# Group norm, 2:4 sparse 3x3 convolution and residual: the two fp16 snapshots of a quad are subtracted on VectorE and injected by one matmul

**Profiler page.** One profiled execution on the slowest core, in us unless ns is written; L12 is line 12 of the kernel. 1 busy time (PEld: TensorE's weight loads), 2 busy tenths in 40 slices (PEclk: granted clock), 3 DMA queues, 4 the chain that ended last, 5 costly groups with the idle time before them and its releaser, 6 DMA issues.

```text
span 1969.6 us, 28133 instructions
## 1 busy us (share of the span) xinstructions
PE 1880.1 (95%) x9983; PEld 979.7 (50%) x9983; DVE 1734.9 (88%) x1774; ACT 1389.6 (71%) x1684; POOL 135.0 (7%) x247
## 2 busy tenths in 40 slices
PE   0499999999999999999999999999999999999998
PEld 0245555555555555555555555555555555555554
DVE  7999898989989899898988989899898989989871
ACT  4677777777777777777777777777777777775542
POOL 4000000000000000000000000000000000000000
PEclk9799999999999999999999999999999999999999
DMA  8656566665666666666666666566566666654421
GB/s 254 173 176 197 180 198 195 194 198 182 204 188 190 192 182 196 191 199 196 189 191 189 199 196 194 185 188 200 175 205 184 195 196 191 195 166 140 141 75 75
DMA packets 173001, 362.15 MB, mean 184 GB/s; under 512 B 72032, under 2 KB 144096, under 8 KB 172896
## 3 DMA queue, kind: packets, MB, share of 16 engines
q1 hardware_dynamic: 140640, 155.00, 31.9%
q0 software_dynamic: 32256, 205.54, 28.4%
HBM read 232.03 MB, written 128.45 MB: 183 GB/s over the span
## 4 chain that ended last, share of the span: by engine, by line
PE 94%; DVE 3%; DMA 1%; issue 1%; ACT 0%; SPq 0%; POOL 0%; DVEq 0%; ACTq 0%; POOLq 0%
PE banks L798 89%; PE banks L853 2%; PE banks L855 2%; DMA mask_c<-mask_dram 1%; DVE parts L548 1%; DMA xs<-x 0%; DVE mask_b L629 0%; SPq L270 0%; DVE z L638 0%; DVE x L644 0%; PE banks L784 0%; ACT xb L396 0%; DVE tmp L612 0%; DVE part_stat L552 0%; DVE tmp L613 0%
## 5 line engine op out<-in xcount | busy, mean ns | idle before, releaser
L798 PE MATMUL banks<-x,w_hi 128*128 128x444 f16 (+3 forms) x4032 | 834.2, 352 | 0.0
L798 PE MATMUL banks<-v,w_sum 128*128 128x444 f16 (+1 forms) x2688 | 583.3, 353 | 32.9 <-issue 29.4
L798 PEld LDWEIGHTS banks<-x,w_hi 128*128 128x128 f16 x4032 | 395.4, 98 | 367.5 <-issue 2.4
L457 ACT ACTIVATE junk<-xs,shift 128x1792 f16<-128x1792 f32 x214 | 380.6, 1779 | 44.3 <-DVE shift L534 37.2
L798 PEld LDWEIGHTS banks<-v,w_sum 128*128 128x128 f16 x2688 | 262.9, 99 | 275.9 <-issue 33.3
L431 ACT ACTIVATE xs<-banks,w_pow 128x448 f32<-128x448 f32 x224 | 139.9, 624 | 297.2 <-PE banks L855 297.2
L798 PE MATMUL banks<-v,w_lo 128*128 128x444 f16 (+1 forms) x1344 | 327.7, 353 | 2.8 <-ACT m L419 2.8
L798 PE MATMUL banks<-v,w_hi 128*128 128x444 f16 (+1 forms) x1344 | 328.2, 353 | 0.0
L644 DVE SCALAR_TENSOR_TENSOR x<-z,params,x 128x1792 f16<-128x1792 f32 x112 | 233.3, 2083 | 99.9 <-ACT x L404 99.9
L413 ACT ACTIVATE m<-banks 128x448 f16<-128x448 f32 x224 | 121.7, 543 | 183.1 <-PE banks L798 183.1
L638 DVE SCALAR_TENSOR_TENSOR z<-xs,params,mask_c 128x1792 f32<-128x1792 f32 x112 | 232.9, 2080 | 3.8 <-DMA mask_c<-mask_dram 3.8
(11 more groups left out here) (86 smaller groups left out, 1258.1 us busy)
## 6 DMA issues: line engine op xcount, KB each, us to landing
xs<-x POOLq DMA_DIRECT2D x112, 896.0 KB, 4.9
out<-xs POOLq DMA_DIRECT2D x112, 896.0 KB, 3.8
xb<-x SPq DMA_DIRECT2D x444, 224.0 KB, 4.4
mask_dram<-mask_b SPq DMA_DIRECT2D x112, 224.0 KB, 3.2
mask_c<-mask_dram SPq DMA_DIRECT2D x112, 224.0 KB, 4.6
xs<-x SPq DMA_DIRECT2D x4, 224.0 KB, 7.5
v<-weight SPq DMA_DIRECT2D x1, 576.0 KB, 3.6
inject_s<-inject SPq DMA_DIRECT2D x1, 64.0 KB, 9.4
```

Source lines behind the costliest of these rows:

```text
L457: nc.scalar.activation(junk[:, :], xs[:, p, pix(k)], ACT.Square if square else ACT.Identity, bias=shift[:, 0:1], scale=1.0, accum_out=sums ...
L798: return nc.tensor.matmul(dst[:, :, u:v], w, src[:, :, u + dx:v + dx], start=start, stop=stop, skip_group_check=True)
```

**Starting point.**

| | before |
|---|---|
| median of 3 runs | 1968.21 us |
| profiled execution, its time and its span | 1971.12 us, 1969.6 us |
| TensorE matmul busy | 1880.1 us (95%), 9983 instructions |
| VectorE busy | 1734.9 us (88%), 1774 instructions |
| ScalarE busy | 1389.6 us (71%), 1684 instructions |
| GpSimd busy | 135.0 us (7%) |
| chain that ended last | PE 94%, DVE 3%, DMA 1%, issue 1% |
| mean granted TensorE clock | 0.992 |

**Reference program.**

```
def nm_sparsify(t):                 # blocks of 4 channels, the 2 largest magnitudes stay
    b = t.reshape(-1, 4); a = abs(b)
    thr = top_k(a, 2)[0][:, 1:2]
    return where((a >= thr) & (a != 0), b, 0)

def gn(v):                          # 32 groups of 4 channels, per image
    return (v - mean(v)) / sqrt(var(v) + 1e-5)

out = x + conv3x3(nm_sparsify(gn(x)), nm_sparsify(weight), padding=1) + bias[:, None, None]
```

**Modification.** VectorE gets one fp16 subtraction of 128x448 elements a quad, `cross`, which forms 2·m1 - both in the place of m1. ScalarE writes m1 with twice the scale. The first `cross` of a slot stands ahead of the comparisons, the second behind the threshold. TensorE waits for it and does one identity matmul instead of two. Since `both` has a single buffer, ScalarE waits for the `cross` of the quad before when it writes it.

```diff
-        inject_s = sb("inject_s", [P, 2, P], F16)
+        inject_s = sb("inject_s", [P, P], F16)
...
             def keep_m1(t, p, s, q):
...
-                                     scale=MSCALE).then_inc(m1_kept, 1)
+                                     scale=2 * MSCALE).then_inc(m1_kept, 1)
             def keep_both(t, p, s, q):

                 act.wait_ge(both_done, QUADS * t + q + 1)
+                if not isinstance(t, int) or QUADS * t + q > 0:
+                    act.wait_ge(crossed, QUADS * t + q)
...
+            def cross(t, q):
+
+                dve.wait_ge(both_kept, QUADS * t + q + 1)
+                V.tensor_tensor(m16[:, q, :], m16[:, q, :], m16[:, 2, :], ALU.subtract).then_inc(crossed, 1)
...
             def slot(i, b, p, s, t):
                 more = exists(t + CHUNKS)
+                cross(t, 0)
                 if exists(t + 4):
                     compare(t + 4, *ahead(i, p, s, 4))
...
                 if exists(t + 4):
                     threshold(t + 4, *ahead(i, p, s, 4))
+                cross(t, 1)
                 if exists(t + 3):
                     low(t + 3, *ahead(i, p, s, 3))
...
                 main(p, s, q, 0, False)
                 odd = banks[:, bank_set(p, s, q), 1, 0:TPIX]
-                nc.tensor.matmul(odd, inject_s[:, 0, :], m16[:, q, :], start=False, stop=True,
-                                 skip_group_check=True)
-                nc.tensor.matmul(odd, inject_s[:, 1, :], m16[:, 2, :], start=False, stop=True,
+                pe.wait_ge(crossed, QUADS * t + q + 1)
+                nc.tensor.matmul(odd, inject_s[:, :], m16[:, q, :], start=False, stop=True,
                                  skip_group_check=True).then_inc(quad_done, 1)
...
-        "inject": np.stack([2 * inject, -inject], axis=1),
+        "inject": inject,
```

More of the change, by code:

```diff
@@ L207, in conv_kernel @@
         both_kept = sem("both_kept")
+        crossed = sem("crossed")
         quad_done = sem("quad_done")
@@ L287, in _ @@
             sp.dma_start(ident_s[:, :], ident).then_inc(consts_in, 16)
-            sp.dma_start(inject_s[:, :, :], inject).then_inc(consts_in, 16)
+            sp.dma_start(inject_s[:, :], inject).then_inc(consts_in, 16)
             sp.dma_start(avg_c[:, :], avg_chan).then_inc(consts_in, 16)
```

**Predicted.** The prediction took TensorE to bound the kernel: 224 matmuls at 0.19 us save 42.6 us, giving 1925.6 us, plus 6 us for stalls in statistics slots makes 1931.6 us. It predicted 1931.5 us, range 1925 to 1944 us.

**Outcome.** The edit saved 1.3% of the run time.

The changed kernel takes 1942.97 us, the median of 4 runs (1939.55 to 1943.09), against 1968.13 us (1967.78 to 1968.29, 4 runs) for the kernel before. The ratio is 0.9867, with a 95% interval of 0.9855 to 0.9879: 25.2 us, or 1.3%, faster. The forecast was 1931.5 us, with a range of 1925 to 1944 us.

A forecast was written before the change was run, and what follows sets the result against it.

The forecast's parts named there:

- The price of the matmul: TensorE, steady slots: each of 224 quads loses one matmul worth 0.19 us, 42.6 us in all, giving 1925.6 us.
- The price of the subtraction: VectorE, 224 new subtractions: bounded by 0.27 and 0.62 us, estimated at 0.35 us each, 0.7 us a slot.
- VectorE did stay just ahead: Ordinary slot: additions and the slot's shortening take 1.08 us of VectorE's idle 1.77 us, so it stays just ahead.
- both subtractions are ready two to three microseconds before their matmul: Ordinary slot: VectorE finishes both subtractions two to three microseconds before the TensorE matmul that needs them.
- The rival in which VectorE becomes the bound in all slots: All 112 slots: 0.62 us subtractions lengthen each by 0.5 us, 56 us against 42.6 us: 1981 us; slower had chance 0.03.
- The slot with statistics: Slots with statistics: the subtraction follows VectorE's late residual, TensorE stalls 0.4 us for each of 15 images, 6 us back.
- the one that took ordinary slots and slot 2 for the whole run: Whole kernel: 42.6 us saved in the quads and 6 us taken back in statistics slots were the only terms.

**Why the prediction was right in direction and 11.5 us too low.**

**The main cause of the outcome.** Each of the 224 quads (8 rows of an image, worked in an even and an odd bank) lost one identity matmul, and TensorE, which bounds the kernel, takes 8.15 us for an ordinary quad instead of 8.34 us. This is 0.19 us each and 42.6 us in all, on the path that sets the end. With the subtractions left out altogether the kernel took 1929.7 us, 38.6 us less than before. With them it takes 1943.0 us, so VectorE's new work costs 13.3 us. It costs nothing in ordinary slots, where a quad takes 8.15 us with the subtractions and without them; it costs where TensorE idles longer: at the jumps of the loop, around slot 2 of each image, and at the start.

**The price of the matmul was right.** The prediction took 0.19 us, the distance between starts, and not the 0.35 us for which each is shown. In the changed kernel the distance of the injections confirms it to 0.01 us.

**The price of the subtraction was right, and VectorE did stay just ahead.** The prediction estimated 0.35 us and expected VectorE's idle 1.77 us in an ordinary slot to cover the two. Measured were 0.38 us, with the start of the next operation 0.30 us behind, and VectorE is left with 0.24 us of idle time for ScalarE and 0.40 us for TensorE. The forecast that both subtractions are ready two to three microseconds before their matmul was somewhat high: the median is 1.7 us for the first of a slot and 1.9 us for the second. The rival in which VectorE becomes the bound in all slots (1981 us) did not come about, as the 8.15 us of an ordinary quad show.

```profile
1144.51 2.08 DVE L647 SCALAR_TENSOR_TENSOR x<-z,params,x 128x1792 f16<-128x1792 f32 x1 [0.24 <-ACT x L405]
1147.00 1.09 DVE L656 TENSOR_TENSOR v<-x 128x1792 f16<-128x1792 f16 x1 [0.40 <-PE banks L864]
```

**The slot with statistics was right.** The prediction took back 6 us, 0.4 us in each of 15 images, for a subtraction that stands behind VectorE's late residual in slot 2, where the statistics of the next image are worked in. An injection is the identity matmul that adds a snapshot to the odd bank. At this one TensorE waits 0.20 us by the trace, in 14 images, and the distances between one injection and the next show that it loses more than the idle time says: 5.9 us in all against the kernel before. Moving the subtraction ahead of the residual gained nothing (1943.2 us), since TensorE then waited 0.48 us for the residual: VectorE is late there as a whole.

**The step that failed is the one that took ordinary slots and slot 2 for the whole run.** Its sum has no term for two places.

The first is the jump from the end of the loop, whose body holds two images, to its start, which TensorE meets six times. The kernel before idles 0.81 to 1.28 us there and the changed kernel 1.79 to 1.97 us, and with slower matmuls behind one of them this comes to 7.0 us. The idle time goes with how long before the body's last matmul the last event that TensorE waits for has come, here at the fourth of the six jumps. A snapshot is ScalarE's fp16 copy of the even bank, and the low part is the second fp16 half of the input, which VectorE makes:

| kernel | event is there ahead of the last matmul's start, us | idle at the fourth jump, us |
|---|---|---|
| before | 5.2 (snapshot kept) | 0.82 |
| before, a wait added for the same snapshot | 5.2 | 0.96 |
| changed, no subtraction | 5.0 (snapshot kept) | 1.28 |
| changed, the body's last subtraction earlier | 4.5 (subtraction) | 1.33 |
| changed, the wait nine matmuls ahead | 2.3 (subtraction) | 1.89 |
| changed | 2.3 (subtraction) | 1.79 |
| before, a wait for a late event | 0.2 (low part) | 4.37 |

The two runs that settle it change nothing but that event. Adding to the kernel before a wait for something that is there 0.2 us ahead, and that delays its own matmul by nothing, cost 33.4 us (1969.2 to 2002.6 us), for six idle times of 4.7 us on average instead of 1.0 us and the slower matmuls behind them. Moving one subtraction of the loop body ahead took the six idle times from 1.9 to 1.1 us on average. Where the wait stands matters little: a wait for a snapshot long kept, on the same last matmul, was free, and with the wait for the subtraction nine matmuls ahead the idle times were still 1.5 to 1.9 us. Counted from the event and not from the last matmul, TensorE's first matmul behind the jump starts 4.5 to 4.7 us later in the changed kernel, and 4.9 to 5.9 us later with the late event: nearly the same delay behind events that come 2.3 and 0.2 us ahead. Where the event comes 4.5 us or more ahead, an idle time of 0.7 to 1.5 us is left, whose cause no run shows. So a wait is free only if enough time lies between its event and the jump. The reading that fits is that TensorE's instruction stream halts at a wait until the event has come, reaches the jump only after it, and that what it needs to go on from the loop's start then lies bare behind the last matmul. The trace shows the idle time and what moves it; it doesn't show the instruction stream itself, so this last step is a reading and not shown. The Trainium skill, page "Runtime: NRT & Kernel Launch", section "Instruction fetch mechanics", says that a taken branch whose target isn't in the current window of pages forces a fetch before execution goes on. The idle time at every jump, 0.7 us or more in every kernel, agrees with it; no run shows that it is a fetch.

The second place is the start. VectorE has the statistics of the second image in front of its first subtraction, and TensorE waits for 4.89 us at the first injection. The profiled execution of the changed kernel reaches the fifth injection 56.4 us after the first matmul of the convolution, without subtractions 51.5 us (125.6 - 74.06). What a run loses there varies: two other kernels with the same code at the start took 55.3 and 53.6 us; the kernel before took 53.8 us, and its two variants with only a wait added 52.1 us each. With the first subtraction ahead of those statistics TensorE waited 4.70 us one injection later, so moving it there didn't remove this wait either.

**The sum as it should have been.** 42.6 us for the matmuls, less 7.0 us at the jumps and 5.9 us around slot 2, is 29.7 us. The median gained 25.2 us, so 4.5 us are left for the start. This last term is a difference, and the start's variation of some 3 us is in it. The starts above bear it out in size: 56.4 us are 2.6 us more than the profiled execution of the kernel before and 4.3 us more than its two variants, and the missing matmuls should have saved 0.8 us of it.

**What to carry to other kernels.**

When work moves from the engine that bounds a kernel to one that is 88% busy, don't stop at the ordinary slot: go through the start, the slots with extra work and the loop's edge, for the other engine is late there first. At the edge of a hardware loop ask when the last event arrives that the bounding engine waits for in the body, and not only whether its matmul is on time. And if a matmul waits for an engine that is late as a whole, reordering that engine can move the wait without removing it, as it did here.

**What the runs showed of the hardware.**

At a jump back TensorE idles even if every operand is there. Over all profiled kernels these idle times are 0.7 to 1.5 us where the last awaited event came 4.5 to 5.2 us ahead of the body's last matmul, 1.5 to 2.3 us at 2.3 us, and 4.4 to 5.4 us at 0.2 us. All the waits concerned compare with a value from a register; waits on constants weren't tried.

A long idle time can be paid twice. In the kernel with the late event the granted clock was 1.00 (2.4 GHz) in the 16 us up to 1036 us, and 0.79 on average in the 16 us that hold the idle 4.37 us, after which part of the stretch ran at the lower level of 1.2 GHz. The six matmuls behind that idle time took 2.42 us, where six at full clock take 1.30 us. In the changed kernel six matmuls took 2.45 us behind the idle 4.89 us at the first injection. With the body's last subtraction earlier, the wait at the same first injection was 3.21 us and the clock stayed up:

```profile
93.00 0.36 PE L868 MATMUL banks<-m,inject_s 128*128 128x448 f16 x1 [3.21 <-DVE m L664]
93.20 1.30 PE L812 MATMUL banks<-v,w_sum 128*128 128x448 f16 x6
```

But the length of the idle time alone doesn't decide it. With the wait nine matmuls ahead, the same wait at the start was 3.37 us and six matmuls behind it took 2.15 us. And of the six jumps of the changed kernel, which idle 1.79 to 1.97 us, only the first has slower matmuls behind it, three in 1.33 us where three at full clock take 0.73 us; the granted clock was 1.00 in the 16 us up to 320 us and 0.89 in the 16 us behind:

```profile
319.83 1.49 PE L808 MATMUL banks<-v,w_sum 128*128 128x448 f16 x6 [1.97 <-issue]
321.11 1.33 PE L808 MATMUL banks<-v,w_lo 128*128 128x448 f16 x3
```
